# Graph network on one core: which engine adds the late turns' sums to the node tiles

## The chip, the cores and the metric

The kernel runs on one core of a Trainium2 chip. The metric is the device time of one launch in microseconds, the median of several runs. The profile page and the trace come from one further execution under the hardware profiler; their times count from the start of its span.

## The reference

What is computed, cut to what matters: 100000 nodes with 32 features, 50000 edges sorted by destination.

```python
h = relu(layernorm(x))
e = concat([h[src], h[dst], edge_attr])            # 50000 x 96
v = relu(e @ W1 + b1) @ W2 + b2                    # 50000 x 32
x = x + maximum(segment_max(v, dst), h)
h = relu(layernorm(x))
x = x + segment_sum(h[src], dst) / maximum(deg, 1)
```

## The kernel before, in words

**Sizes.** The edges are cut into J = 49 groups of 8 chunks of 128 edges (392 chunks). The nodes are cut into 196 tiles of 512 nodes; in the buffer `nodes` a tile is 128 partitions times TW = 128 f32. Since the edges are sorted by destination, a walk through chunks and tiles together needs 592 steps, each one pair of a chunk and a tile: M = 74 turns of 8 steps, two halves (f = 0 and 1) of four steps (q = 0 to 3).

**Phases.** In the first, VectorE prepares tables (which chunk and which tile each step has), then normalises the nodes; meanwhile GpSimd gathers the rows of the destinations. In the second, GpSimd gathers the rows of the sources and the network runs for each edge group; a running maximum goes to `running_max` in DRAM. In the third, GpSimd gathers from `running_max` (line 576, recorded at line 534 with all its gathers), 8 gathers a group, at most three groups ahead of VectorE (`best_ready`), VectorE works out the edge values of group j, and all engines do turn j - 1 of the segment sum. Groups 0 to 48 thus carry turns 0 to 47; turn 48 follows without a group. Turns 48 to 73 come after the last group. They are the late turns: 26 turns, of which the last has one half, so 51 halves (`late_halves`, line 341).

**A half turn of the sum.** VectorE makes four picks, each a 128x512 matrix of zeros and ones (lines 730 and 974: `node_of` is compared with one column of `rel`). ScalarE brings the four chunks' values into `step_rows` (lines 1212 and 1240), after reading a word of steps. TensorE makes 48 matmuls into one PSUM bank (line 1345). The bank is then added to four node tiles of 128x128. Up to turn 47 VectorE adds straight from PSUM (line 970). In the late turns ScalarE first copies the bank to `sums_out` in SBUF (line 1237), which frees the bank for TensorE, and VectorE adds from there (line 988). The semaphore `added` counts the additions: each waits for the one before, ScalarE's copy for the half of the turn before, and SyncE's stores of the output for pairs of finished groups. Two steps of a half can share a tile, hence the order.

**Order around the change.** VectorE's late loop (lines 1054 to 1068) is written out: in half k it makes the four picks for the next turn's same half, each followed by one addition of half k - 1. So additions run one half behind.

**Where a tile lies.** An addition's address comes from a register. `tile_words` holds one word for each half, four tile numbers in it (packed by VectorE in the preparation, lines 656 to 664). `tile_word` (line 330) loads such a word into a register of the asking engine; `tile_in` (line 337) takes one number out. VectorE loads 32 words ahead of the third phase (two for each of turns 46 and 47, and the first KEPT = 28 halves of the late turns, lines 958 and 959) and one more in each later half (line 1066). GpSimd has no work after its last gather.

**Other lines that rows name.** GpSimd's first instructions are four small iotas, two affine_selects of 128x128 f32 (lines 523 and 525, behind VectorE's memsets of lines 593 and 594) and two iotas of 196 and 512 elements a partition (lines 527 and 528). Before the gathers of the second phase it waits for SyncE's first 26 stores of `x_plus_h` (line 395; the wait is line 560), before those of the third for the stores of `running_max`, for the indices (line 570) and for `low_out` (line 571). Line 315 is the load of a word of steps, line 332 that of a word of tiles, line 980 the register operations of a late addition's address, line 654 the ORs that pack the step words.

Of the kernel before, what the change touches and what calls it, by code (L numbers as in the profile page):

```python
# [8 lines left out]
I32 = mybir.dt.int32  # L9
U32 = mybir.dt.uint32  # L10
ALU = mybir.AluOpType
# [7 lines left out]
NB = 8  # L19
# [4 lines left out]
HALF = 4  # L24
# [10 lines left out]
def gnn_kernel(nc, x, src, dst, edge_attr, W1, b1, W2, b2, out):  # L35
# [10 lines left out]
    J = -(-E // GE)  # L46
# [4 lines left out]
    NT = -(-N // TILE)  # L51
# [16 lines left out]
    KEPT = 28  # L68
# [3 lines left out]
    assert NT <= 256 and HALF == 4  # L72
# [9 lines left out]
    with ExitStack() as ctx:  # L82
        def sb(name, shape, dt=F32):
            return ctx.enter_context(nc.sbuf_tensor(name, shape, dt))
# [15 lines left out]
        tile_words = sb("tile_words", [1, 2 * M], U32)  # L100
# [229 lines left out]
        def tile_word(eng, t, f):  # L330

            _, v = nc.values_load_multi_w_load_instructions(  # L332
                tile_words[0:1, 2 * t + f:2 * t + f + 1], engines=(eng.engine,), min_val=0, max_val=(1 << 31) - 1,
                skip_runtime_bounds_check_because="the word was packed from four tiles")
            return v[0]

        def tile_in(word, q):
            v = word >> (8 * min(q, 2)) & 255 if q else word & 255
            return (v + (word >> 24) if q == 3 else v).with_bounds(min_val=0, max_val=NT - 1)
# [177 lines left out]
        def _(pool):  # L517
# [13 lines left out]
            def gather(rows, table, index, j, landed):  # L531
                for k in range(NB):
                    c = j * NB + k
                    pool.indirect_dma_start(  # L534
                        rows(k), None, table,
                        bass.IndirectOffsetOnAxis(ap=index[:, c:c + 1], axis=0)).then_inc(landed, 16)
# [34 lines left out]
            pool.wait_ge(low_out, 16)  # L571
            for j in range(J):
                r, i = j % RING, j // RING
                if j >= RING:
                    pool.wait_ge(best_ready, j - RING + 1)
                gather(lambda k: rows2[r][:, k, :], cand_dram, idx, j, gathered2[r])

        @block.vector
        def _(dve):
            chain = [0]  # L580

            def link(ins):
                chain[0] += 1
                ins.then_inc(prep, 1)
                dve.wait_ge(prep, chain[0])
# [55 lines left out]
            for k in range(NB):  # L641
# [3 lines left out]
            a_row, step_bits = (before.rearrange("p j c -> p (j c)")[0:1, k * STEPS:(k + 1) * STEPS].bitcast(I32).rearrange(  # L645
                "a (m r) -> a m r", r=NB) for k in range(2))
            link(dve.tensor_copy(a_row, a_b[0:1, :].rearrange("a (m r) -> a m r", r=NB)))
            link(dve.tensor_tensor(step_bits, a_row, a_row[:, :, 0:1].to_broadcast([1, M, NB]), ALU.subtract))
            for n in range(1, NB):
                ins = dve.tensor_scalar(step_bits[:, :, n], step_bits[:, :, n], FIELD + (n - 1) * BITS, None,  # L650
                                        ALU.logical_shift_left)
            link(ins)
            for n in range(1, NB):
                link(dve.tensor_tensor(step_bits[:, :, 0] if n < NB - 1 else steps[:, :],
                                       a_row[:, :, 0] if n == 1 else step_bits[:, :, 0], step_bits[:, :, n], ALU.bitwise_or))
            t_q = before.rearrange("p j c -> p (j c)")[0:1, 0:STEPS].bitcast(I32).rearrange("a (m q) -> a m q", q=HALF)
            link(dve.tensor_copy(t_q, t_b[0:1, :].rearrange("a (m q) -> a m q", q=HALF)))
            link(dve.tensor_tensor(t_q[:, :, 3], t_q[:, :, 3], t_q[:, :, 2], ALU.subtract))
            for q in range(1, HALF):
                ins = dve.tensor_scalar(t_q[:, :, q], t_q[:, :, q], 8 * q, None, ALU.logical_shift_left)  # L660
            link(ins)
            for q in range(1, HALF):
                link(dve.tensor_tensor(t_q[:, :, 0] if q < HALF - 1 else tile_words[:, :].bitcast(I32), t_q[:, :, 0],
                                       t_q[:, :, q], ALU.bitwise_or))
# [293 lines left out]
            words_ahead = {t: [tile_word(dve, t, f) for f in range(2)] for t in (J - 3, J - 2)}  # L958
            late_words = [tile_word(dve, t, f) for t, f in late_halves()[:KEPT]]

            def add_tile(t, f, q, word, last_words):
                if last_words:
                    v = cols(nodes, tile_in(last_words[f], q) * TW, TW)
                    dve.lower_ap(v)
                if q == 0:
                    dve.wait_ge(sum_ready[f], t + 1)
                used(dve, added, t * NB + (f * HALF + q))
                if not last_words:
                    v = cols(nodes, tile_of(word, t, f * HALF + q, NT) * TW, TW)
                dve.tensor_tensor(v, v, sum_ps[f][:, q * TW:(q + 1) * TW], ALU.add).then_inc(added, 1)  # L970
# [7 lines left out]
            def place_of(k, q):  # L978
                v = cols(nodes, tile_in(late_words[k], q) * TW, TW)
                dve.lower_ap(v)  # L980
                return v

            def add_at(k, q, v):
                t, f = late_halves()[k]
                if q == 0:
                    dve.wait_ge(sums_copied[f], t - (J - 2))
                dve.wait_ge(added, t * NB + f * HALF + q)
                dve.tensor_tensor(v, v, sums_out[f][:, q * TW:(q + 1) * TW], ALU.add).then_inc(added, 1)  # L988

            def sum_turn(i, halves=2):  # L990
                first = isinstance(i, int) and i == 0
                last_words = words_ahead[i - 1] if isinstance(i, int) and i - 1 in words_ahead else None
                word = None if first or last_words else step_word(dve, i - 1)
                for f in range(2):
                    if first:
                        picks(i, f, rel, pick2_ready)
                    else:
                        picks(i, f, rel, pick2_ready, lambda q: add_tile(i - 1, f, q, word, last_words), f < halves)
                    yield
# [54 lines left out]
            halves = late_halves()  # L1054
            for k, (t, f) in enumerate(halves):
                more = k + 2 < len(halves)
                if more:
                    dve.wait_ge(sum_ready[f], t + 1)
                for q in range(HALF):
                    place = place_of(k - 1, q) if k else None  # L1060
                    if more:
                        pick_at(t + 1, f * HALF + q)
                    if k:
                        add_at(k - 1, q, place)
                if k and k - 1 + KEPT < len(halves):
                    late_words.append(tile_word(dve, *halves[k - 1 + KEPT]))
            for q in range(HALF):
                add_at(len(halves) - 1, q, place_of(len(halves) - 1, q))
# [307 lines left out]
```

## Time and profile before

| | us |
|---|---|
| median of 3 runs | 1646.42 (1645.16 to 1647.25) |
| profiled execution | 1644.86 |
| its span | 1643.1 |
| VectorE busy | 1245.9 (76%) |
| GpSimd busy | 1127.8 (69%) |
| TensorE busy | 711.8 (43%) |
| ScalarE busy | 415.0 (25%) |

The time of an execution is its span and 1.8 us around it. Busy time counts only instructions that compute or, on GpSimd, prepare gathers; what an engine's queue does by itself (waits, register operations, loads of registers) has names that end in q, such as DVEq, and is shown apart. The bars of the page are the span in 40 slices, a digit for each, in tenths.

### The profile page before, as it was taken

Reading aid. Unit: us, or ns where it says so; the run is one execution under the profiler, and the core shown is the slowest. Engines: PE = TensorE matmul, PEld = TensorE weight load, DVE = VectorE, ACT = ScalarE, POOL = GpSimd, SP = SyncE. Lnnn points to the kernel's source line nnn. Section 1 sums busy time; section 2 is a strip of 40 time slices with the busy share of each in tenths; the row PEclk is TensorE's granted clock in tenths of the full one; section 3 lists DMA queues with packets and bytes.
Section 4 is the critical chain, followed back from the end, with each engine's and each line's share of the span. In section 5 each row is a group of like instructions: output and inputs, shape, how many; then the busy total and the mean of one; then the engine's idle time right before and its main releaser. Section 6 shows DMA issues by size and latency. Waiting matters only on the chain.

```text
span 1643.1 us, 34388 instructions
## 1 busy us (share of the span) xinstructions
PE 711.8 (43%) x8542; PEld 485.2 (30%) x8558; DVE 1245.9 (76%) x3617; ACT 415.0 (25%) x1281; POOL 1127.8 (69%) x1188
## 2 busy tenths in 40 slices
PE   4578876000043325656665554122323222222566
PEld 2323332000022213434443332122222222222565
DVE  8589997889983337776776776588877777777888
ACT  0000001553221112221221221233333333333555
POOL 7777777777777777777777774777777777777000
PEclk9999998555575568676767787555555555555555
DMA  4165000885233336666666666422222222222135
GB/s 51 45 176 136 14 14 19 211 208 139 55 71 71 67 67 117 117 117 116 117 120 113 119 117 123 101 52 52 52 52 52 52 52 52 52 51 51 52 116 147
DMA packets 467574, 143.90 MB, mean 88 GB/s; under 512 B 312537, under 2 KB 467259, under 8 KB 467504
## 3 DMA queue, kind: packets, MB, share of 16 engines
q1 hardware_dynamic: 395594, 109.59, 28.6%
q0 software_dynamic: 37632, 19.54, 9.1%
q10 hardware_dynamic: 34278, 14.16, 3.1%
q14 instruction: 65, 0.53, 0.1%
q8 instruction: 5, 0.08, 0.0%
HBM read 81.69 MB, written 61.48 MB: 87 GB/s over the span
## 4 chain that ended last, share of the span: by engine, by line
POOL 67%; issue 24%; DVE 5%; DMA 1%; DVEq 1%; PE 1%; ACT 0%; POOLq 0%; SPq 0%; ACTq 0%
POOL xs L534 23%; POOL edges L534 22%; POOL nodes L534 22%; DVE pick L974 2%; DVE nodes L988 2%; DMA edges<-in_dst 1%; DVEq L980 1%; DMA nodes<-x_and_last_edge,idx 0%; PE bank L1326 0%; DVEq L332 0%; DMA xs<-running_max,idx 0%; DVE pick L730 0%; DVE nodes L970 0%; PE bank L1309 0%; ACT nodes L1161 0%
## 5 line engine op out<-in xcount | busy, mean ns | idle before, releaser
L534 POOL DMA_INDIRECT xs<-running_max,idx x392 | 379.8, 969 | 138.3 <-issue 119.2
L534 POOL DMA_INDIRECT edges<-in_x,edges x392 | 374.7, 956 | 127.3 <-issue 124.7
L534 POOL DMA_INDIRECT nodes<-x_and_last_edge,idx x392 | 371.4, 948 | 123.4 <-issue 123.4
L1345 PE MATMUL bank<-step_rows,pick 128*128 128x32 bf16 x7056 | 211.5, 187 | 411.8 <-DVE pick L730 348.8
L1309 PE MATMUL bank<-nodes,scr 128*128 128x256 f32 x588 | 227.7, 545 | 230.5 <-DVE nodes L825 197.2
L1345 PEld LDWEIGHTS bank<-step_rows,pick 128*128 128x128 bf16 x7056 | 200.1, 104 | 423.5 <-ACT step_rows L1212 231.8
L1309 PEld LDWEIGHTS bank<-nodes,scr 128*128 128x128 f32 x588 | 151.5, 274 | 303.8 <-issue 189.6
L730 DVE TENSOR_SCALAR pick<-node_of,edges 128x512 bf16<-128x512 f16 x592 | 175.7, 361 | 15.5 <-PE bank L1282 8.9
L1282 PE MATMUL bank<-pick,edges 128*128 128x512 bf16 x576 | 150.5, 384 | 44.1 <-DVE pick L730 42.4
L1326 PE MATMUL bank<-nodes,scr 128*128 128x256 f32 x196 | 82.4, 562 | 201.1 <-ACT nodes L1161 201.1
L730 DVE TENSOR_SCALAR pick<-node_of,rel 128x512 bf16<-128x512 f16 x392 | 139.2, 356 | 0.2
L970 DVE TENSOR_TENSOR nodes<-nodes,bank 128x128 f32 x384 | 109.7, 286 | 29.9 <-issue 13.0
L1326 PEld LDWEIGHTS bank<-nodes,scr 128*128 128x128 f32 x196 | 46.7, 263 | 233.7 <-ACT nodes L1161 227.5
L812 DVE TENSOR_REDUCE bank<-nodes 128x8 f32 (+1 forms) x48 | 20.5, 427 | 121.2 <-DMA nodes<-x_and_last_edge,idx 120.6
L1212 ACT ACTIVATE step_rows<-edges 128x96 bf16 x392 | 98.5, 283 | 13.1 <-issue 12.5
L1282 PEld LDWEIGHTS bank<-pick,edges 128*128 (+1 forms) x592 | 56.1, 97 | 137.0 <-issue 93.1
L1153 ACT ACTIVATE nodes<-nodes 128x8 int32 (+1 forms) x49 | 10.5, 214 | 274.6 <-DMA nodes<-x_and_last_edge,idx 274.6
L1017 DVE TENSOR_TENSOR bank<-xs,scr 128x256 f32<-128x256 f32 x49 | 21.3, 435 | 75.7 <-DMA xs<-running_max,idx 73.0
L974 DVE TENSOR_SCALAR pick<-node_of,rel 128x512 bf16<-128x512 f16 x196 | 68.3, 350 | 8.4 <-issue 6.1
L1097 ACT ACT_TABLE_LOAD x1 | 1.3, 1283 | 282.3 <-DVE bank L773 282.3
L1201 ACT ACTIVATE edges<-bank 128x256 f32 (+1 forms) x49 | 18.8, 384 | 171.2 <-DVE bank L1037 171.2
L988 DVE TENSOR_TENSOR nodes<-nodes,scr 128x128 f32 x204 | 58.3, 286 | 0.7
(171 smaller groups left out, 1175.9 us busy)
## 6 DMA issues: line engine op xcount, KB each, us to landing
x_h_gain_of_edge<-nodes SPq DMA_DIRECT2D x147, 128.0 KB, 2.8
scr<-x_h_gain_of_edge SPq DMA_DIRECT2D x49, 384.0 KB
x_and_last_edge<-scr ACTq DMA_DIRECT2D x48, 264.0 KB
nodes<-segment_masks SPq DMA_DIRECT2D x98, 128.0 KB
nodes<-in_x SPq DMA_DIRECT2D x48, 256.0 KB
out<-nodes SPq DMA_DIRECT2D x48, 256.0 KB
x_plus_h<-nodes SPq DMA_DIRECT2D x35, 256.0 KB, 2.3
nodes<-x_plus_h SPq DMA_DIRECT2D x35, 256.0 KB, 3.3
```

The source lines that it names most:

```text
L534: pool.indirect_dma_start(rows(k), None, table, bass.IndirectOffsetOnAxis(ap=index[:, c:c + 1], axis=0)).then_inc(landed, 16)
L730: ins = dve.tensor_scalar(pick[:, f, q, :], node_of[:, :], cols(table, i * NB + (f * HALF + q), 1), None, ALU.is_equal)
L812: dve.tensor_reduce(both[:, 0], XS, AX_X, ALU.add)
L970: dve.tensor_tensor(v, v, sum_ps[f][:, q * TW:(q + 1) * TW], ALU.add).then_inc(added, 1)
L974: ins = dve.tensor_scalar(pick[:, f, q, :], node_of[:, :], rel[:, t * NB + n:t * NB + n + 1], None, ALU.is_equal)
L988: dve.tensor_tensor(v, v, sums_out[f][:, q * TW:(q + 1) * TW], ALU.add).then_inc(added, 1)
L1017: dve.tensor_tensor(best, rows2[r], pk[u][:, :, 1], ALU.max).then_inc(best_ready, 1)
L1212: ins = act.activation(step_rows[:, f, q, :], cols(parts, chunk_of(word, f * HALF + q) * (3 * D), 3 * D), ACT.Copy)
L1282: ins = pe.matmul(t_ps[b][:, :], cols(mark, i * NB + (n - b * P), P), pick[:, f, q, :], start=begin and n == 0, stop=end and n == NB - 1)
L1309: ins = pe.matmul(hid_ps[:, w * EW:(w + 1) * EW], w1_sb[:, o, w, :], v, start=first and w == 0, stop=last and w == 1)
L1326: ins = pe.matmul(msg_ps, w2_sb[:, w, :], hid[:, w * EW:(w + 1) * EW], start=w == 0, stop=w == 1)
L1345: ins = pe.matmul(sum_ps[f][:, (q * H4 + h) * D:(q * H4 + h + 1) * D], pick[:, f, q, h * P:(h + 1) * P], step_rows[:, f, q, w * D:(w + 1) ...
```

## The change

The 204 additions of the late turns move from VectorE to GpSimd, behind its last gather. VectorE's late loop only makes picks, with the same wait for the sum of the turn before. GpSimd loads 26 words, one for each late turn, ahead of its first gather of the third phase and behind the waits there, and keeps them in registers. The words change their form: one for each turn with eight fields (a first tile of 9 bits and seven differences of 3 bits), packed with the same seven shifts and seven ORs as the step words, in place of one for each half with four tile numbers. VectorE still makes the additions of turns 46 and 47 from such words (two loads).

```diff
-        tile_words = sb("tile_words", [1, 2 * M], U32)
+        tile_steps = sb("tile_steps", [1, M], I32)
...
-        def tile_word(eng, t, f):
+        def tile_word(eng, t):
 
             _, v = nc.values_load_multi_w_load_instructions(
-                tile_words[0:1, 2 * t + f:2 * t + f + 1], engines=(eng.engine,), min_val=0, max_val=(1 << 31) - 1,
-                skip_runtime_bounds_check_because="the word was packed from four tiles")
+                tile_steps[0:1, t:t + 1], engines=(eng.engine,), min_val=0, max_val=(1 << FIELD + (NB - 1) * BITS) - 1,
+                skip_runtime_bounds_check_because="the word was packed from these fields")
             return v[0]
 
-        def tile_in(word, q):
-            v = word >> (8 * min(q, 2)) & 255 if q else word & 255
-            return (v + (word >> 24) if q == 3 else v).with_bounds(min_val=0, max_val=NT - 1)
+        def tile_in(word, n):
+            first = word % (1 << FIELD)
+            more = word // (1 << FIELD + (n - 1) * BITS) if n else 0
+            return (first + (more % (1 << BITS) if n < NB - 1 else more) if n else first).with_bounds(min_val=0, max_val=NT - 1)
+
+        def tile_at(eng, word, n):
+            v = cols(nodes, tile_in(word, n) * TW, TW)
+            eng.lower_ap(v)
+            return v
...
             pool.wait_ge(low_out, 16)
+            pool.wait_ge(table_ready, 1)
+            tiles_of_turn = {t: tile_word(pool, t) for t in range(J - 1, M)}
             for j in range(J):
...
                 gather(lambda k: rows2[r][:, k, :], cand_dram, idx, j, gathered2[r])
+
+            for t, f in late_halves():
+                for q in range(HALF):
+                    v = tile_at(pool, tiles_of_turn[t], f * HALF + q)
+                    if q == 0:
+                        pool.wait_ge(sums_copied[f], t - (J - 2))
+                    pool.wait_ge(added, t * NB + f * HALF + q)
+                    pool.tensor_tensor(v, v, sums_out[f][:, q * TW:(q + 1) * TW], ALU.add).then_inc(added, 1)
...
+            dve.tensor_copy(tile_bits[:, :, 0], t_b[0:1, :].rearrange("a (m r) -> a m r", r=NB)[:, :, 0])
+                ins = dve.tensor_scalar(tile_bits[:, :, n], step_bits[:, :, n], -1.0, float(n), ALU.mult, ALU.add)
...
-            halves = late_halves()
-            for k, (t, f) in enumerate(halves):
-                more = k + 2 < len(halves)
-                if more:
-                    dve.wait_ge(sum_ready[f], t + 1)
+            for t, f in late_halves()[:-2]:
+                dve.wait_ge(sum_ready[f], t + 1)
                 for q in range(HALF):
-                    place = place_of(k - 1, q) if k else None
-                    if more:
-                        pick_at(t + 1, f * HALF + q)
-                    if k:
-                        add_at(k - 1, q, place)
-                if k and k - 1 + KEPT < len(halves):
-                    late_words.append(tile_word(dve, *halves[k - 1 + KEPT]))
-            for q in range(HALF):
-                add_at(len(halves) - 1, q, place_of(len(halves) - 1, q))
+                    pick_at(t + 1, f * HALF + q)
```

## Rows read from the trace of the kernel before

**Rows 1.** The page: GpSimd's busy tenths in 40 slices, and the chain by engine

```profile
POOL 7777777777777777777777774777777777777000
...
POOL 67%; issue 24%; DVE 5%; DMA 1%; DVEq 1%; PE 1%; ACT 0%; POOLq 0%; SPq 0%; ACTq 0%
```

**Rows 2.** Waits of GpSimd in the third phase: us in total, times, longest

```profile
POOL xs L534 <- issue: 119.2, 391, 0.3
```

**Rows 3.** The chain that ended last, around the third phase's start: start us, us

```profile
1018.68 0.50 issue
1019.18 0.95 POOL xs L534
...
1020.43 0.94 POOL xs L534
```

**Rows 4.** Timeline of the tail's start and of its end: start us, us, engine

```profile
1517.20 0.95 POOL L534 DMA_INDIRECT xs<-running_max,idx  x1 [0.30 <-issue]
...
1533.54 0.60 ACT L1237 ACTIVATE scr<-bank 128x512 f32<-128x512 f32 x1 [1.45 <-PE bank L1345]
1533.67 1.14 DVE L974 TENSOR_SCALAR pick<-node_of,rel 128x512 bf16<-128x512 f16 x4
...
1533.90 2.92 PE L1345 MATMUL bank<-step_rows,pick 128*128 128x32 bf16 x96 [0.40 <-DVE pick L730]
...
1635.32 4.41 DVE L988 TENSOR_TENSOR nodes<-nodes,scr 128x128 f32 x13
```

**Rows 5.** Groups of instructions of the tail, 1533.5 to 1640

```profile
L974 DVE TENSOR_SCALAR pick<-node_of,rel 128x512 bf16<-128x512 f16 x196 | 68.3, 350 | 8.4 <-issue 6.1 <-PE bank L1345 0.8
...
L988 DVE TENSOR_TENSOR nodes<-nodes,scr 128x128 f32 x204 | 58.3, 286 | 0.7
L1240 ACT ACTIVATE step_rows<-edges 128x96 bf16 x196 | 39.8, 273 | 0.1
```

**Rows 6.** Timeline of two picks, with an addition between, in the tail

```profile
1634.13 0.35 DVE L974 TENSOR_SCALAR pick<-node_of,rel 128x512 bf16<-128x512 f16 x1
...
1634.60 0.35 DVE L974 TENSOR_SCALAR pick<-node_of,rel 128x512 bf16<-128x512 f16 x1
```

**Rows 7.** Waits of the tail, 1533.5 to 1640

```profile
ACT scr L1237 <- DVE nodes L988: 37.4, 48, 1.5
```

**Rows 8.** Register loads on two queues; GpSimd's last wait but one

```profile
L332 DVEq TENSOR_LOAD <-tile_words x32: 299/308/554, 1020.5 to 1031.2; - x32
...
L315 ACTq TENSOR_LOAD <-steps x74: 273/282/612, 1043.4 to 1632.7; - x74
...
L570 POOLq EVENT_SEMAPHORE  x1: 676/676/676, 1017.7 to 1017.7; - x1
```

**Rows 9.** Timeline of GpSimd's first instructions, with what released one

```profile
1.70 0.17 DVE L594 MEMSET edges<- 128x128 f32 x1
...
2.04 0.29 POOL L523 TENSOR_SCALAR_AFFINE_SELECT edges<-edges 128x128 f32<-128x128 f32 x1 [0.79 <-DVE edges L594]
...
2.53 0.30 POOL L527 IOTA edges<- 128x196 int32 x1
2.78 0.58 POOL L528 IOTA edges<- 128x512 int32 x1
```

**Rows 10.** Register operations for the places of the late additions

```profile
L980 DVEq FUSED_REGOPS  x204: 57/57/184, 1535.5 to 1639.1; - x102
```

**Rows 11.** A chained OR of the table; GpSimd's and SyncE's queues to 420 us

```profile
L654 DVE TENSOR_TENSOR nodes<-nodes 1x74 int32<-1x74 int32 x6 | 1.7, 283 | 0.2
...
L560 POOLq EVENT_SEMAPHORE  x1: 43/43/43, 400.0 to 400.0; - x1
...
L395 SPq DMA_DIRECT2D x_plus_h<-nodes x35: 378/379/410, 289.1 to 418.3; - x35
```

**Rows 12.** Gathers from 60 to 270 us, and from 300 to 390

```profile
L534 POOL DMA_INDIRECT edges<-in_x,edges x166 | 158.4, 954 | 53.2 <-issue 53.2
...
L534 POOL DMA_INDIRECT edges<-in_x,edges x72 | 68.1, 946 | 22.0 <-issue 22.0
```

More of the change, by code:

```diff
@@ L9 @@
 I32 = mybir.dt.int32
-U32 = mybir.dt.uint32
 ALU = mybir.AluOpType
@@ L67, in gnn_kernel @@
     FIELD, BITS = 9, 3
-    KEPT = 28
     assert D == Q and IN == 3 * D and HID == 2 * D and TAIL % NB == 0 and 0 < TP < P and J % 2 == 1
@@ L71, in gnn_kernel @@
     assert 32 <= FULL and J < M and J <= P and STEPS <= 2 * 512 and STEPS % 2 == 0 and DFIRST < J
-    assert NT <= 256 and HALF == 4
     assert C <= 1 << FIELD and NB <= 1 << BITS and STEPS - NB + HALF >= C + NT - 1
@@ L643, in _ @@
             ins.then_inc(hot_ready, 1)
-            a_row, step_bits = (before.rearrange("p j c -> p (j c)")[0:1, k * STEPS:(k + 1) * STEPS].bitcast(I32).rearrange(
-                "a (m r) -> a m r", r=NB) for k in range(2))
+            a_row, step_bits, tile_bits = (
+                before.rearrange("p j c -> p (j c)")[0:1, k * STEPS:(k + 1) * STEPS].bitcast(I32).rearrange(
+                    "a (m r) -> a m r", r=NB) for k in range(3))
             link(dve.tensor_copy(a_row, a_b[0:1, :].rearrange("a (m r) -> a m r", r=NB)))
@@ L648, in _ @@
             link(dve.tensor_tensor(step_bits, a_row, a_row[:, :, 0:1].to_broadcast([1, M, NB]), ALU.subtract))
+            dve.tensor_copy(tile_bits[:, :, 0], t_b[0:1, :].rearrange("a (m r) -> a m r", r=NB)[:, :, 0])
             for n in range(1, NB):
-                ins = dve.tensor_scalar(step_bits[:, :, n], step_bits[:, :, n], FIELD + (n - 1) * BITS, None,
-                                        ALU.logical_shift_left)
+                ins = dve.tensor_scalar(tile_bits[:, :, n], step_bits[:, :, n], -1.0, float(n), ALU.mult, ALU.add)
@@ L652, in _ @@
             link(ins)
[L653 to L658, printed above, removed]
@@ L659, in _ @@
-            for q in range(1, HALF):
-                ins = dve.tensor_scalar(t_q[:, :, q], t_q[:, :, q], 8 * q, None, ALU.logical_shift_left)
+            for bits in (step_bits, tile_bits):
+                for n in range(1, NB):
+                    ins = dve.tensor_scalar(bits[:, :, n], bits[:, :, n], FIELD + (n - 1) * BITS, None,
+                                            ALU.logical_shift_left)
             link(ins)
-            for q in range(1, HALF):
-                link(dve.tensor_tensor(t_q[:, :, 0] if q < HALF - 1 else tile_words[:, :].bitcast(I32), t_q[:, :, 0],
-                                       t_q[:, :, q], ALU.bitwise_or))
+            for bits, first, table in ((step_bits, a_row[:, :, 0], steps), (tile_bits, tile_bits[:, :, 0], tile_steps)):
+                for n in range(1, NB):
+                    link(dve.tensor_tensor(bits[:, :, 0] if n < NB - 1 else table[:, :],
+                                           first if n == 1 else bits[:, :, 0], bits[:, :, n], ALU.bitwise_or))
@@ L957, in _, with add_tile @@
             dve.wait_ge(y_in, 16 * YEARLY)
[L958 to L964, printed above, removed]
+            tiles_of_turn = {t: tile_word(dve, t) for t in range(J - 3, J - 1)}
+            def add_tile(t, f, q, word):
+                known = isinstance(t, int) and t in tiles_of_turn
+                if known:
+                    v = tile_at(dve, tiles_of_turn[t], f * HALF + q)
                 if q == 0:
@@ L967, in add_tile @@
                 used(dve, added, t * NB + (f * HALF + q))
-                if not last_words:
+                if not known:
                     v = cols(nodes, tile_of(word, t, f * HALF + q, NT) * TW, TW)
@@ L976, in pick_at @@
                     ins.then_inc(pick2_ready[f], 1)
[L978 to L988, printed above, removed]
             def sum_turn(i, halves=2):
                 first = isinstance(i, int) and i == 0
-                last_words = words_ahead[i - 1] if isinstance(i, int) and i - 1 in words_ahead else None
-                word = None if first or last_words else step_word(dve, i - 1)
+                known = isinstance(i, int) and i - 1 in tiles_of_turn
+                word = None if first or known else step_word(dve, i - 1)
                 for f in range(2):
@@ L997, in sum_turn @@
                     else:
-                        picks(i, f, rel, pick2_ready, lambda q: add_tile(i - 1, f, q, word, last_words), f < halves)
+                        picks(i, f, rel, pick2_ready, lambda q: add_tile(i - 1, f, q, word), f < halves)
                     yield
```

## The prediction

> **What bounds the kernel now.** I read the page first, for who is busy where [rows 1]. GpSimd is busy in 37 of the 40 slices and then not at all; its gathers make up two thirds of the chain that ended last, and "issue", the 0.3 us between them, most of the rest. So the run is two things after another: a GpSimd queue until about 1518 us, then a tail without GpSimd. The waits [rows 2] show that in the third phase it was held by nothing but its own issue time: 391 gaps of at most 0.3 us, so only the first of its 392 gathers waited for anybody. The chain there [rows 3] shows the release: the last running_max store lands at 1018.68, the first gather starts at 1019.18, and from then on one gather starts every 1.25 us. Whatever is put between that landing and the first gather moves the whole third phase by as much.
>
> The tail is read from the timeline [rows 4]. The last gather is issued at 1517.20; groups 47 and 48 drain; the first copied sum of the late turns is done at 1533.54 + 0.60 = 1534.14; the last VectorE addition ends at 1635.32 + 4.41 = 1639.73, and stores fill the last 3.4 us. That is 105.6 us for 51 halves, 2.07 each. Who sets this pace? [Rows 5]: VectorE makes 196 picks and 204 additions. Four picks in a row take 1.14 us, 0.26 from start to start [rows 4]; a pick with an addition takes 0.47 [rows 6], so a half needs 1.88 on VectorE alone, and the word loads between the early ones make up the rest. TensorE needs 2.92 / 2 = 1.46 per half [rows 4] and ScalarE 0.60 + 0.81 = 1.41 (39.8 us for 49 halves of rows). The waits of this stretch [rows 7] agree: ScalarE's copies wait 37.4 us for VectorE's additions. VectorE bounds the tail.
>
> **The change, part by part.** (a) VectorE loses 204 additions and 51 late word loads. Left are 4 x 0.26 = 1.05 us per half, under TensorE's 1.46. If additions cost nothing, the loop for one half (sums 1.46, copy 0.60, rows 0.81, and some 0.3 for four hand-overs: 3.17 us in every two halves) would set 1.58 per half, or 51 x 1.58 = 81 us in place of 105.6.
>
> (b) GpSimd gets 26 word loads, behind its waits for the candidates, the indices and low_out, ahead of the first gather of the third phase. VectorE's 32 loads of the same kind started between 1020.5 and 1031.2 [rows 8], 0.345 us apart with a duration of 0.308. ScalarE's queue does one in 0.282; with the same gap GpSimd's would be 0.31 apart (bounds: 0.28 and 0.345, so 7.3 to 9.0 us for 26). I take 26 x 0.31 = 8.1 us. Nothing hides them: they stand in program order behind a wait that ends at 1017.7 + 0.68 = 1018.4 [rows 8], and the queue behind never catches up because it is issue-bound. So +8.1 us on the path. VectorE's own loads lay in its wait for the first gathered group, so taking most of them away gives nothing back.
>
> (c) GpSimd gets 204 additions of 128x128 f32 with two operands in SBUF, each waiting for the one before through "added". No row shows such an addition on GpSimd, so I build it from its early rows [rows 9]. An affine_select of the same 128x128 f32, one input, takes 0.294. The two iotas, 196 and 512 wide, take 0.297 and 0.577: 0.89 ns an element. A second operand read at that rate adds 128 x 0.89 = 0.11: 0.41 us. The restart: VectorE's memset ends at 1.70 + 0.17 = 1.87 and the affine_select that waits for it starts at 2.04, 0.17 later. A chained addition therefore comes every 0.41 + 0.17 = 0.58 us. The bounds are 0.294 + 0.03 (one-input price, restarting as VectorE's 13 last additions do: 4.41 / 13 = 0.34 apart at 0.30 each), which is under the 1.58 per half of (a), and, above, the additions taking turns with the picks (first rival). I take 0.58, because both its parts are GpSimd's own rows of this shape. So 204 x 0.58 = 118.3 us from 1534.14, ending at 1652.5 instead of 1639.7: +12.7 us. The copies and sums keep up: they need 1.58 per half and GpSimd 2.32. ScalarE's wait for "added" is now a wait for GpSimd, and behind it in its queue stand the rows of the next sum; with 0.7 us a half to spare they are never what GpSimd waits for.
>
> The GPSIMD Engine Reference of the Trainium skill (3.1) has a two-input elementwise operation at about 2.6 cycles of 1.2 GHz an element, since the two reads share a port. By it the data part is 0.28 instead of 0.23, the pace 0.63, and the sum some 10 us longer, an estimate from that page.
>
> (d) Register work. For the addresses of its 204 additions VectorE's queue ran 204 fused register operations of 0.057 us [rows 10] and some plain ones, ahead of each addition's wait, so beside the work before. GpSimd's form, from a word of eight fields, has a shift or division, a remainder, a sum and a scaling; at most 5 x 0.057 = 0.29 us, which fits under the 0.58 of the addition before. I take nothing; if its queue does not run ahead, it is up to 204 x 0.29 = 59 us.
>
> (e) The table. In come 22 short VectorE operations (a copy, 7 multiply-adds, 7 shifts, 7 chained ORs), at the 0.28 of a chained OR of this length at most 6.2 us; out go 8 on the tile words, for which I credit nothing. Cover: GpSimd is in its gathers then and first asks for VectorE's work at 400.0, where its wait takes 0.043 [rows 11]. It asks for the 26th of 35 stores of x plus h, which go out evenly from 289.1 to 418.3: the 26th at 289.1 + 25 x 3.8 = 384. That leaves 16 us for its landing and for a delay of up to 6.2, so nothing is added; without this cover up to 6.2 would be.
>
> Sum: 8.1 + 12.7 = +20.8 us. The profiled execution took 1644.9 (span 1643.1), 1.6 under the median of 1646.4. So 1665.7 for an execution like it, 1667 against the median. With the second operand at half or one and a half times its 0.11 us the additions come 0.53 to 0.63 apart, and the forecast's own range is 1657 to 1677.
>
> **Rivals.** First, **picks and additions take turns.** A pick moves 512 elements in 0.26 us from start to start, while an addition takes 0.47 - 0.26 = 0.21 for 128 [rows 4, 6]: the pick handles several elements at a time. If neither engine can work while the other does, a pair takes 0.26 + 0.41 = 0.67 with the restart hidden behind the pick, 2.68 per half: 49 x 2.68 + 2 x 2.32 = 136 us, +30.4, with the loads 1685; with the restart outside, 0.84 a pair and 1718. Against it: GpSimd's gathers took 0.954 us on average from 60 to 270 us, the time of VectorE's first 592 picks, and 0.946 from 300 to 390, without any [rows 12]. But a gather is not an addition with two operands in SBUF, so this is weak evidence. Between picks that come in a burst of 1.1 us per 2.3, and additions that leave 0.17 of each 0.58 free, much of this would be absorbed. SBUF — State Buffer in the Trainium skill (Who interferes with whom) has exactly this rule, an exclusive lock on a shared pair of ports for the whole instruction; by it the time is this rival's.
>
> Second, on the other side, **GpSimd restarts at once.** At the tail's end VectorE restarts within 0.03 us; if the 0.17 is mostly the hand-over from another engine, and the second read is free, an addition comes every 0.32 to 0.40, the loop of (a) decides at 1.58 per half, and the tail ends at 1534.14 + 81 = 1615: -25 + 8 = -17, 1630. The point of balance is (1639.73 - 8.1 - 1534.14) / 204 = 0.478 us per addition; under 0.46 it is faster by over 0.2%. The one-input 0.294 plus the full 0.17 is 0.46 and lies right there.
>
> Third, **the change's loads do not count** (they overlap the waits, or the gathers catch up): then only the tail, 1659. The program order and the 391 issue gaps speak against it.
>
> **How the numbers follow.** A measurement of this kernel tells about 0.2%, 3.3 us, from no change. Forecast 0.48; taking turns, with register work not hidden, 0.24; additions near the balance of 0.478, 0.12, of which 0.08 lie within 0.2%; fast restart 0.13; loads off the path 0.03. Faster: 0.13 and 0.03 of the balance case, 0.16. Same 0.08. Slower 0.76. The range leaves out the far end of the fast rival and of the first one: 1642 to 1690.
>
> **What would show it.** Right: the first gather of the third phase 8 us after the landing of the last running_max store, with 26 loads between; the last gather near 1525; additions on GpSimd of about 0.4 us starting 0.58 apart; ScalarE's copies waiting for GpSimd for about 0.9 us a half; VectorE busy about half of the tail. The first rival shows as additions or picks longer when they meet, and a shorter spacing of the last additions, after the last pick, than of the ones before. The second shows as copies that wait for TensorE and a spacing under 0.46. The forecast is wrong if the tail from the first copy to the last addition is under 110 us or over 130, or if the third phase does not move.

## The result, and the profile after

The changed kernel took 1668.2 us, median of 4 runs (1663.5 to 1670.7), the kernel before 1645.8 (4 runs, 1645.1 to 1647.3): ratio 1.0132, interval 1.0108 to 1.0156, so +22.4 us. The forecast was +20.8, and 1667. Its profiled execution, the shortest of the four, took 1663.5, span 1661.7: 18.6 over the span before. The parts below are read against that 18.6.

The page of the changed kernel: span, busy times, VectorE's and GpSimd's busy tenths, the chain by engine and by line.

```profile
span 1661.7 us, 34117 instructions
...
PE 712.6 (43%) x8558; PEld 482.4 (29%) x8558; DVE 1241.9 (75%) x3427; ACT 414.8 (25%) x1281; POOL 1219.5 (73%) x1392
...
DVE  8589998889983357767776764688887877888885
...
POOL 7777777777777777777777772777777777774886
...
POOL 70%; issue 23%; POOLq 3%; DMA 1%; DVE 1%; PE 0%; ACT 0%; DVEq 0%; SPq 0%; ACTq 0%
POOL xs L537 23%; POOL edges L537 22%; POOL nodes L537 22%; POOL nodes L589 4%; POOLq L341 2%; DMA edges<-in_dst 1%; POOLq L329 0%; DMA nodes<-x_and_last_edge,idx 0%; PE bank L1313 0%; DVE pick L741 0%; DMA xs<-running_max,idx 0%; PE bank L
```

VectorE's line of the page of the kernel before:

```profile
DVE  8589997889983337776776776588877777777888
```

Against [rows 1], GpSimd's bar now ends in 4886 in place of 7000: it is the busier of the two in the tail. VectorE's bar ended in 888 before the change and ends in 885 after it, although VectorE lost 204 additions. That is the first thing that doesn't fit the forecast's "busy about half of the tail". The 3% of POOLq in the chain are new as well; two of the three are the register operations of the additions' addresses (line 341). Whether these cost anything is settled by an experiment below.

**The start of the third phase.** The chain that ended last, from the landing of the last running_max store (start us, us):

```profile
1016.89 0.61 POOLq L329
...
1025.44 0.29 POOLq L329
1025.73 0.73 issue
1026.47 0.94 POOL xs L537
```

And what GpSimd's queue runs by itself: word loads, register operations of the tile addresses, the closing drain; then SyncE's drain (durations are ns min/median/max, then first and last start).

```profile
L329 POOLq TENSOR_LOAD <-tile_steps x26: 284/292/606, 1016.9 to 1025.4; - x26
...
L341 POOLq FUSED_REGOPS  x204: 96/215/240, 1506.7 to 1653.8; - x102
...
L79 POOLq DRAIN  x1: 7122/7122/7122, 1654.4 to 1654.4; - x1
...
L79 SPq DRAIN  x1: 13/13/13, 1657.2 to 1657.2; - x1
```

The landing is at 1016.9 (1018.7 in [rows 3]), then 26 loads of 292 ns (median), one every 0.34 us on average, then the first gather at 1026.47. From landing to gather it is now 9.6 us, where [rows 3] has 0.5: +9.1.

**The tail.** Its timeline: the last gather, the first additions, a stretch with picks and additions, the four picks of one half behind a wait for TensorE, the last six additions.

```profile
1520.73 0.94 POOL L537 DMA_INDIRECT xs<-running_max,idx  x1 [0.30 <-issue]
...
1537.56 2.49 POOL L589 TENSOR_TENSOR nodes<-nodes,scr 128x128 f32 x4 [15.89 <-ACT scr L1224]
...
1538.72 11.05 DVE L984 TENSOR_SCALAR pick<-node_of,rel 128x512 bf16<-128x512 f16 x24 [0.58 <-PE bank L1332]
...
1540.21 4.50 POOL L589 TENSOR_TENSOR nodes<-nodes,scr 128x128 f32 x8 [0.15 <-POOL nodes L589]
...
1549.98 1.88 DVE L984 TENSOR_SCALAR pick<-node_of,rel 128x512 bf16<-128x512 f16 x4 [0.22 <-PE bank L1332]
...
1651.67 3.18 POOL L589 TENSOR_TENSOR nodes<-nodes,scr 128x128 f32 x6
```

Groups of instructions by line and form, from 1541 to 1660:

```profile
L589 POOL TENSOR_TENSOR nodes<-nodes,scr 128x128 f32 x199 | 94.9, 477 | 19.2 <-POOL nodes L589 3.7
L984 DVE TENSOR_SCALAR pick<-node_of,rel 128x512 bf16<-128x512 f16 x187 | 87.8, 531 | 17.6 <-PE bank L1332 17.6
```

And the wait that sets the tail's pace, 1538 to 1662:

```profile
ACT scr L1224 <- POOL nodes L589: 48.1, 48, 1.6
```

ScalarE's copies wait for GpSimd's additions, 48.1 us in 48 times, where [rows 7] has 37.4 for VectorE's. The 204 additions run from 1537.56 to 1654.85, 117.3 us, or 0.575 each; the forecast said 118.3 at 0.58. But the terms inside differ. An addition is busy for 0.455 us, not 0.41, and the next starts 0.533 after it (the last six: 3.18 = 5 x 0.533 + 0.455 + 0.06 for one longer gap). So the restart is 0.08, not 0.17. And the pick, 350 ns on average in [rows 5], has become 531.

The same 18.6 us as a sum: the landing came 1.8 earlier and the gathers of the third phase, first start to last start, took 494.3 instead of 498.0; loads +9.1; last gather to first addition 16.8 against 16.9 to the first copy; additions 117.3 against 105.6, +11.7; from the last addition to the end of the span 6.85 against 3.33, +3.5. That is -1.8 - 3.7 + 9.1 - 0.1 + 11.7 + 3.5 = 18.7. The two negative terms belong to gathers and stores that the change doesn't touch, and they differ between profiled executions: the kernel before with an edit behind its last gather, the third experiment, has 493.4. The last term was in no step of the forecast.

### The profile page after: what moved, and what is told of

It is laid out like the page before. It is cut to its first block, busy times and chain, and to the rows that moved or that the text cites. A ratio compares the mean times of both kernels' runs of the same rounds, so it can differ in the third digit from the quotient of the medians.

```text
span 1661.7 us, 34117 instructions
## 1 busy us (share of the span) xinstructions
PE 712.6 (43%) x8558; PEld 482.4 (29%) x8558; DVE 1241.9 (75%) x3427; ACT 414.8 (25%) x1281; POOL 1219.5 (73%) x1392
## 4 chain that ended last, share of the span: by engine, by line
POOL 70%; issue 23%; POOLq 3%; DMA 1%; DVE 1%; PE 0%; ACT 0%; DVEq 0%; SPq 0%; ACTq 0%
POOL xs L537 23%; POOL edges L537 22%; POOL nodes L537 22%; POOL nodes L589 4%; POOLq L341 2%; DMA edges<-in_dst 1%; POOLq L329 0%; DMA nodes<-x_and_last_edge,idx 0%; PE bank L1313 0%; DVE pick L741 0%; DMA xs<-running_max,idx 0%; PE bank L1296 0%; DVE nodes L980 0%; ACT nodes L1148 0%; DMA running_max<-nodes 0%
## 5 line engine op out<-in xcount | busy, mean ns | idle before, releaser
L741 DVE TENSOR_SCALAR pick<-node_of,rel 128x512 bf16<-128x512 f16 x392 | 140.9, 361 | 0.1
L589 POOL TENSOR_TENSOR nodes<-nodes,scr 128x128 f32 x204 | 97.7, 479 | 35.5 <-ACT scr L1224 15.9
L984 DVE TENSOR_SCALAR pick<-node_of,rel 128x512 bf16<-128x512 f16 x196 | 91.0, 526 | 18.2 <-PE bank L1332 18.2
```

The lines of the kernel that those rows point to most:

```text
L589: pool.tensor_tensor(v, v, sums_out[f][:, q * TW:(q + 1) * TW], ALU.add).then_inc(added, 1)
L741: ins = dve.tensor_scalar(pick[:, f, q, :], node_of[:, :], cols(table, i * NB + (f * HALF + q), 1), None, ALU.is_equal)
L984: ins = dve.tensor_scalar(pick[:, f, q, :], node_of[:, :], rel[:, t * NB + n:t * NB + n + 1], None, ALU.is_equal)
```

## The experiments

Every ratio is against the kernel before, run on the same chip. "Tail" is from the start of the first late addition to the end of the last. In the kernel before the first one starts 1.7 us behind the first copy, so its tail by this measure is 1639.73 - 1535.84 = 103.9, and not the 105.6 above:

```profile
1535.84 0.28 DVE L988 TENSOR_TENSOR nodes<-nodes,scr 128x128 f32 x1
```

### The changed kernel once more

> The changed kernel as it is, for a time beside the others of this call. Every theory: 1.011 to 1.015 of the kernel before, and the first to the last addition on GpSimd takes 117.3 us again.

1665.8 against 1642.2, ratio 1.0146 (1.0131 to 1.0162), tail 117.1 us. Its additions have 452/456/896 ns (minimum, median, maximum). The gains of the others are reckoned from this 1.0146. The first comparison's 1.0132 would make each of them 0.0014, or 2.3 us, smaller.

### The word loads ahead of the waits

```diff
+            pool.wait_ge(table_ready, 1)
+            tiles_of_turn = {t: tile_word(pool, t) for t in range(J - 1, M)}
             for u in range(SLOTS):
                 pool.wait_ge(cand_out[u], 16 * (TURNS - u))
...
             pool.wait_ge(low_out, 16)
-            pool.wait_ge(table_ready, 1)
-            tiles_of_turn = {t: tile_word(pool, t) for t in range(J - 1, M)}
```

> The changed kernel with its 26 word loads on GpSimd moved ahead of the waits for the candidates, where GpSimd is idle for some 15 us. Theory: the loads lie on the path (26 x 0.33 = 8.6 us between the last running_max landing and the first gather), so the first gather comes 0.5 us after the landing and the run is 8 to 9 us shorter than the changed kernel, about 1659 to 1660. Rival (the gathers catch up, or the loads only displace a wait): within 2 us of the changed kernel, 1667.

1655.9, ratio 1.0094 (1.0078 to 1.0111), tail 117.2. The chain of this kernel at the phase's start:

```profile
1016.24 1.71 DMA running_max<-nodes
1018.21 0.94 POOL xs L537
```

The gather starts 0.3 us behind the landing; the loads had run from 983.3 to 992.3, in GpSimd's wait. The ratio falls by 0.0052, 8.5 us (by 0.0038, 6.2 us, from the first comparison's 1.0132), and in the profile the stretch from landing to gather by 9.3. The loads stood on the path, and the rival by which they don't count falls.

### The kernel before, with GpSimd kept to the end

In the kernel before, GpSimd waits behind its last gather for the last addition and then clears one column of a spare tile.

```diff
+            pool.wait_ge(added, (M - 1) * NB + HALF)
+            pool.memset(mark_end[:, :], 0.0)
```

> The kernel before, with one thing added: after its last gather GpSimd waits for the last addition of VectorE and then clears one column of a buffer of its own. Theory: the closing drain of GpSimd's queue takes some 6.6 us after GpSimd's last instruction (7.1 in the changed kernel, beginning 0.49 before its last addition ended), so the last addition is followed by 6.7 to 7 us instead of 3.4 and the run is 3.3 us longer, 1649. Rival: the drain only waits for GpSimd's own transfers, long finished; then it is short here and the run is 1646.

1645.2, ratio 1.0021 (1.0009 to 1.0032): +3.4 us for an instruction of 98 ns. GpSimd's and SyncE's lines in this kernel:

```profile
L579 POOL MEMSET mark_end<- x1: 98/98/98, 1636.9 to 1636.9; 128x1 f32 x1
...
L82 POOLq DRAIN  x1: 6723/6723/6723, 1636.8 to 1636.8; - x1
...
L82 SPq DRAIN  x1: 13/13/13, 1639.9 to 1639.9; - x1
```

The same two lines in the kernel before:

```profile
L82 POOLq DRAIN  x1: 21945/21945/21945, 1502.8 to 1502.8; - x1
...
L82 SPq DRAIN  x1: 13/13/13, 1642.8 to 1642.8; - x1
```

SyncE has the last store's landing at 1639.9, and the span ends at 1643.8, 0.2 after GpSimd's drain (1636.8 + 6.7 = 1643.6). In the kernel before the drain ends at 1502.8 + 21.9 = 1524.7, which is 6.6 after the last gather (1517.20 + 0.95 [rows 4]) and under the tail. In the changed kernel it is 1654.4 + 7.1 = 1661.5, 6.6 after the last addition, when SyncE had been done since 1657.2. So with GpSimd's work the last of this launch, its closing drain lies on the path. Why the drain takes this long, no run shows.

### No late picks

VectorE still waits for each late sum and signals, but makes no late pick. The kernel leaves out the late picks' part of the result: the late sums come from whatever `pick` held.

```diff
-                for q in range(HALF):
-                    pick_at(t + 1, f * HALF + q)
+                dve.sem_inc(pick2_ready[f], 1)
```

> The changed kernel without VectorE's 196 picks of the late turns (left out of the computation: TensorE uses the picks of the turn before again; the semaphores are raised as before). Theory: picks and additions take turns at something, and the additions pay little: without picks every half takes 2.20 us like the undisturbed ones now, so the first to the last addition takes 112 us instead of 117.3 and the run is 5 us shorter. By the first rival of the prediction in full (the picks cost each addition their whole time) the additions would be far faster, under 100 us. By no interference at all: 117 us as now.

1659.9, ratio 1.0115 (1.0099 to 1.0132), tail 112.2. GpSimd's additions in this kernel:

```profile
L589 POOL TENSOR_TENSOR nodes<-nodes,scr x204: 452/453/461, 1538.1 to 1649.9; 128x128 f32 x102
```

All 204 take 452 to 461 ns. Undisturbed, a half takes 3 x 0.533 + 0.605 = 2.20, with one more wait instruction (for the copy) in the longer gap, and 51 x 2.20 = 112.2. The picks cost GpSimd's additions 5 us of the 117. They don't set the pace: the chain of additions does.

### The last two halves on VectorE

```diff
-            for t, f in late_halves():
+            for t, f in late_halves()[:-2]:
...
+            for t, f in late_halves()[-2:]:
+                for q in range(HALF):
+                    v = tile_at(dve, last_words[t], f * HALF + q)
...
+                    dve.tensor_tensor(v, v, sums_out[f][:, q * TW:(q + 1) * TW], ALU.add).then_inc(added, 1)
```

> The changed kernel with the additions of the last two halves (8 of 204) given back to VectorE, which has no picks left then. Theory: GpSimd's closing drain of 6.6 us then starts some 4.5 us earlier and runs beside VectorE's 8 additions (2.7 us) and the last stores (3.4 us): about 1.8 us from the faster additions and 2.5 to 4 us from the hidden drain, 4 to 6 us shorter than the changed kernel, about 1663. Rival (the drain costs nothing by itself): 1.8 us shorter at most.

1659.5, ratio 1.0108 (1.0092 to 1.0125), 0.0038 or 6.2 us under the first experiment's, 0.0024 or 3.9 us under the first comparison's. In the profiles the time from the first late addition to the end of the span falls from 124.1 to 119.7 us, by 4.4. The two drains:

```profile
L79 POOLq DRAIN  x1: 7122/7122/7122, 1653.8 to 1653.8; - x1
...
L79 SPq DRAIN  x1: 13/13/13, 1660.2 to 1660.2; - x1
```

GpSimd's drain ends at 1653.8 + 7.1 = 1660.9, SyncE's at 1660.2: with the last two halves on VectorE all but 0.7 us of the drain lies beside the rest of the work. VectorE's additions at the end also come faster (0.34 [rows 4] against 0.53). The expectation was 4 to 6 us, and the three readings lie about there.

### No chain, no registers

Fixed tiles in place of the words' (the 26 loads and all register operations go), and no wait for the addition before, but for the first and the last eight. The sums go to other tiles than they should; what the kernel leaves out is the place and the order of the additions.

```diff
-                    v = tile_at(pool, tiles_of_turn[t], f * HALF + q)
+                    n = (t - (J - 1)) * NB + f * HALF + q
+                    n = n if n < NT else NT + n % (HALF - 1)
+                    v = nodes[:, n * TW:(n + 1) * TW]
...
-                    pool.wait_ge(added, t * NB + f * HALF + q)
+                    if n >= NT or t == J - 1 and f == q == 0:
+                        pool.wait_ge(added, t * NB + f * HALF + q)
```

> The changed kernel with GpSimd's additions at fixed tiles in rising order (so into wrong tiles), without the waits on the addition before and without the 26 word loads. Theory: of the 0.533 us from start to start within a half, 0.455 is the addition and 0.078 the wait for its end and the start after it; without the wait they follow each other at once or overlap a little, as the two affine_selects at the start (0.24 apart at 0.29 each), so 0.40 to 0.45 apart, and the tail becomes 4 x 0.43 = 1.7 us per half, near the pace of sums and copies. Rival: the pace is that of GpSimd's queue (0.22 us of register operations each), not of the chain; then fixed tiles bring it far lower, but so they would in the run with wide additions.

1635.8, ratio 0.9965 (0.9950 to 0.9980), tail 95.4. This kernel's additions and picks:

```profile
L591 POOL TENSOR_TENSOR nodes<-nodes,scr x204: 448/501/897, 1531.7 to 1626.7; 128x128 f32<-128x128 f32 x102
...
L986 DVE TENSOR_SCALAR pick<-node_of,rel x196: 343/541/547, 1531.2 to 1621.1; 128x512 bf16<-128x512 f16 x196
```

Its timeline in mid-tail:

```profile
1559.52 6.57 DVE L986 TENSOR_SCALAR pick<-node_of,rel 128x512 bf16<-128x512 f16 x14
...
1559.88 6.52 POOL L591 TENSOR_TENSOR nodes<-nodes,scr 128x128 f32<-128x128 f32 x14
```

Now both engines always have work, and both come every 6.57 / 14 = 0.47 us: fourteen picks and fourteen additions in the same 6.6 us, one of each in turn. Behind the last pick two additions follow without a wait and without a pick beside them:

```profile
1621.86 0.87 POOL L591 TENSOR_TENSOR nodes<-nodes,scr 128x128 f32<-128x128 f32 x2
```

With 0.46 for the second, they start 0.41 apart (so does one other pair of this trace; elsewhere a pick lies between). The pick's own spacing is 0.26 [rows 4], so neither engine alone would set 0.47; the one holds the other up. I had expected 0.40 to 0.45 and 1.7 us a half, which is what the additions alone would give; with the picks it is 1.87. But a pair is also far under 0.26 + 0.41 = 0.67, the first rival's price: 0.2 us of each pair's work lies side by side even at full load. The pick is stretched much more (0.26 to 0.47) than the addition (0.41 to 0.47). The chain of this kernel in its last eight additions, which keep the wait for `added` but have no pick beside them and no register operation:

```profile
1622.87 0.46 POOL nodes L591
1623.34 0.07 issue
1623.40 0.46 POOL nodes L591
1623.87 0.07 issue
1623.94 0.46 POOL nodes L591
```

Again 0.53 from start to start. In the changed kernel each addition has a register operation of 215 ns ahead of it, and the spacing is the same 0.533 (the last six additions above). So the register work is free. The wait for the engine's own addition leaves 0.08 us idle, not 0.17, and makes the spacing 0.12 longer than the 0.41 without it.

### One wide addition a half

One addition of 128x512 into four neighbouring fixed tiles, no loads, no register operations. Here too the sums go to other tiles than they should.

```diff
-                for q in range(HALF):
...
+                n = min((t - (J - 1)) * NB + f * HALF, NT - 1)
+                v = nodes[:, n * TW:(n + HALF) * TW]
...
+                pool.tensor_tensor(v, v, sums_out[f][:, :], ALU.add).then_inc(added, HALF)
```

> The changed kernel with one addition of 128x512 in place of four of 128x128, at fixed tiles (so into wrong tiles), with its wait on the addition before, without the 26 word loads. It measures GpSimd's price per element: by the prediction's 1.78 ns an element 0.455 + 384 x 0.00178 = 1.14 us; by 2.6 cycles of 1.2 GHz, 2.17 ns, 1.29 us. Either way GpSimd is no longer the bound, the tail goes by the loop of sum, copy and rows at 1.5 to 1.6 us per half, and the first to the last addition takes 77 to 82 us.

1643.7, ratio 1.001 (1.000 to 1.002), tail 104.5. I had expected a much shorter tail, and was wrong. The additions and picks of this kernel:

```profile
L587 POOL TENSOR_TENSOR nodes<-nodes,scr x51: 1261/1370/1659, 1525.9 to 1629.1; 128x512 f32<-128x512 f32 x51
...
L982 DVE TENSOR_SCALAR pick<-node_of,rel x196: 338/341/1370, 1525.3 to 1626.4; 128x512 bf16<-128x512 f16 x196
```

The wide addition's shortest, 1261 ns, less the 452 of a narrow one, over 384 elements: 2.11 ns an element, against the 0.89 + 0.89 = 1.78 of the prediction. So the data part of 128 elements is 0.27 us and 0.18 are fixed (452 less 270). The GPSIMD Engine Reference of the Trainium skill (3.1) has 2.6 cycles of 1.2 GHz, 2.17 ns, an element for two inputs; the run agrees.

What I missed is in the second line. Most picks take 341 ns, but 48 of the 196 take 1352 to 1370, the duration of an addition. One such pair:

```profile
1560.85 1.37 POOL L587 TENSOR_TENSOR nodes<-nodes,scr 128x512 f32<-128x512 f32 x1 [0.69 <-ACT scr L1222]
...
1561.01 1.36 DVE L982 TENSOR_SCALAR pick<-node_of,rel 128x512 bf16<-128x512 f16 x1
```

A pick that starts behind a wide addition is held until that one ends. For VectorE a half is then three picks of 0.26 and 1.28 from the start of the held one to the next, 2.07, and 51 x 2.07 = 105.6, near the measured 104.5. The wide addition took GpSimd off the bound (it waits for ScalarE's copy, 0.69 us here), but the tail fell only from 117.1 to 104.5, no further than in the kernel before, since one pick in four is held for nearly the whole of an addition.

### Picks from PSUM

The changed kernel, but VectorE reads its late picks' input from a PSUM bank that holds a copy of `node_of` in f32.

```diff
-                ins = dve.tensor_scalar(pick[:, f, q, :], node_of[:, :], rel[...], None, ALU.is_equal)
+                ins = dve.tensor_scalar(pick[:, f, q, :], banks[2][:, :], rel[...], None, ALU.is_equal)
...
+            dve.tensor_copy(banks[2][:, :], node_of[:, :]).then_inc(x2_ready, 1)
```

> The changed kernel with VectorE's late picks reading the node numbers from a PSUM bank (an f32 copy made once ahead of the late turns) in place of SBUF. Theory: picks and additions shut each other out because a pick in its fast form reads SBUF through what GpSimd needs. A pick from PSUM does not: it is slower by itself (512 elements one at a time, some 0.6 to 0.7 us), but its duration is then the same beside an addition as without, and the additions take 0.455 us and come 0.533 apart with none longer, while VectorE sets the tail at 2.3 to 2.7 us per half. Rival (any two instructions of the two engines on SBUF exclude each other, the write of the pick too): picks and additions still alternate, with picks of very different lengths, and a half takes 4 x (0.6 + 0.46) = over 4 us.

1686.8, ratio 1.0265 (1.0235 to 1.0295), tail 133.7. This kernel's additions and picks:

```profile
L589 POOL TENSOR_TENSOR nodes<-nodes,scr x204: 453/454/461, 1544.1 to 1677.3; 128x128 f32 x102
...
L984 DVE TENSOR_SCALAR pick<-bank,rel x196: 743/744/751, 1544.3 to 1672.7; 128x512 bf16<-128x512 f32 x196
```

The pick from PSUM takes 744 ns, one starts every 0.658 (196 from 1544.3 to 1672.7), and VectorE sets the pace, 4 x 0.658 = 2.63 a half. What matters is the spread: though VectorE now writes picks to SBUF for most of the tail, no addition is longer than 461 ns and no pick longer than 751. In the changed kernel additions reach 894 and the picks have 339/608/649. So it isn't enough that both engines are busy: the hold-up comes with picks that read f16 from SBUF (type and place changed together here, so this run can't say which of the two does it). SBUF — State Buffer in the Trainium skill (Who interferes with whom) has an exclusive lock on a shared pair of ports for the length of an instruction; the strict alternation, the picks of 1370 ns and their absence here agree with it. The price of a pair doesn't, if the length is counted from start to start: 0.47 measured, 0.67 by that count.

### Words of a turn, but VectorE adds

The kernel before with the changed kernel's words (one a turn), taken apart by masks and shifts, and all 28 loads ahead of the third phase's work on VectorE. GpSimd has nothing in the tail.

```diff
-            words_ahead = {t: [tile_word(dve, t, f) for f in range(2)] for t in (J - 3, J - 2)}
-            late_words = [tile_word(dve, t, f) for t, f in late_halves()[:KEPT]]
+            turn_words = {t: tile_word(dve, t) for t in range(J - 3, M)}
...
-                if k and k - 1 + KEPT < len(halves):
-                    late_words.append(tile_word(dve, *halves[k - 1 + KEPT]))
```

> The kernel before with VectorE's additions as they are, but with the change's form of words (one for a turn, eight fields, taken apart by shifts and masks): all 26 are loaded ahead of the third phase and none in the late halves. Theory: the 23 loads in the late halves cost the tail 2.07 - 1.88 = 0.19 us per half on average, 9 us of 105.6; without them it takes 96 us and the run is 8 to 9 us faster than before, 0.995 of it. Rival: the longer register work for eight fields sets the pace of VectorE's queue (over 0.47 us for a pick and an addition), and the gain is lost; then 1.000 or slower.

1636.7, ratio 0.9967 (0.9955 to 0.9979): 5.4 us faster than the kernel before, so this version beats both kernels. I had expected 8 to 9 us, which lies outside the interval (3.4 to 7.4); the tail gained more than the whole run did. It is 96.5 us against 103.9 before. Its register operations:

```profile
L977 DVEq ALU_OP  x382: 40/45/46, 1538.0 to 1634.5; - x191
L977 DVEq FUSED_REGOPS  x204: 65/67/67, 1538.1 to 1634.6; - x102
```

And ScalarE's wait for the additions:

```profile
ACT scr L1232 <- DVE nodes L985: 30.1, 48, 0.9
```

The pair of pick and addition comes every 0.465 us as in [rows 6], so the 7.4 us of the tail are put down to the 23 loads that VectorE made among its late halves, 0.32 each. The form of the words and the packing changed with them. Where the other 2 us of the run went is open. The wait of [rows 7] falls from 37.4 to 30.1.

### Loads early, and the last four halves on VectorE

The second experiment's loads with the fifth's split, at four halves.

> The changed kernel with both removable costs removed: the 26 loads ahead of the waits, and the additions of the last four halves on VectorE. Theory: 8 to 9 us from the loads, and from the end 4 x 2.28 = 9.1 us of GpSimd's additions plus 6.85 replaced by some 6 us of VectorE's additions plus 3.4, so 6 to 7 us: together 14 to 15 us under the changed kernel, 1.005 to 1.006 of the kernel before, and no further, since the tail's pace of 2.3 us against 2.07 per half stays.

1652.5, ratio 1.0054 (1.0035 to 1.0072). As expected (1.005 to 1.006). Both avoidable costs of the change are gone: 3.2 us from the last addition to the end. What is left is the slow chain on GpSimd, a tail of 114.3 against 103.9.

## Why the prediction was right, and where not

**What bounds the kernel**: right. The third phase moved by what was put between landing and first gather, and ScalarE's copies wait for the additions before and after.

**(a) VectorE's relief**: right that it doesn't bind, but it isn't busy for half of the tail only: 87.8 us of the 119 from 1541 to 1660 go into 187 picks, 531 ns each, as each may be held by an addition.

**(b) The loads**: right in place, somewhat small in size: 26 x 0.31 = 8.1 against +9.1 in the profile and 8.5 by the ratios (6.2 from the first comparison). The average spacing of 0.34 is that of VectorE's loads, the upper bound of the prediction; the duration of 0.292 lies between ScalarE's 0.282, which I took, and VectorE's 0.308.

**(c) The additions**: the sum came out right (118.3, measured 117.3 and 117.1), its terms did not, and that it agrees so closely is luck. The step "0.41 + 0.17" put the second operand at 0.89 ns an element and took the restart from a hand-over between two engines. Measured: 0.455 + 0.08, 0.07 more once in four for the wait on the copy, and 0.025 for picks in the way: 0.455 + 0.078 + 0.018 + 0.025 = 0.576. Too little work and too long a restart cancelled. The rate for two inputs of the GPSIMD Engine Reference of the Trainium skill (3.1) was the better one, 2.17 ns against the 2.11 measured, but set on my restart it gave 0.63, and that was further off than my 0.58.

**(d) Register work**: right. It takes 215 ns and costs nothing, since 0.53 between additions is the same without it. It runs while the addition before does: one lies at 1649.96 to 1650.18 and the addition ahead of its own at 1650.00 to 1650.45. So it lies beside an addition wherever the chain of the profile lists it.

**(e) The table**: right. GpSimd's gathers around 400 us follow each other with 0.30 us between them in the changed kernel too, so its wait for the stores of x plus h is as short as in [rows 11].

**The closing drain**: missed, +3.5 us. It is a term that the prediction did not have. I took the last stores' 3.4 us for the end in both kernels. With it the terms as measured are 8.5 to 9.1 for the loads, 11.7 and 3.5, so 23.7 to 24.3; the first comparison gave +22.4 and the repeat 0.0146 x 1642 = 24.0. In the profiled execution the earlier landing and the shorter gather queue took 5.5 us off, more than the drain added. So the total of +20.8 is near the measured one with the right path, one term too few and (b) somewhat small.

**The rivals.** Taking turns was rejected as a forecast and is real as a mechanism: at full load picks and additions alternate strictly. Its price was too high even there, 0.67 a pair in the prediction and 0.47 in the run without the chain. In the changed kernel it costs 5 us, not 18 (the rival's 30.4 less the forecast's 12.7). The prediction's reason, that bursts of picks and free time between additions would absorb much of it, fits: VectorE waits for TensorE anyway and bears most of it, 531 in place of 350 ns a pick. The early gathers of [rows 12] said nothing of it, although they ran beside picks. "GpSimd restarts at once" was half true: the restart is 0.08, but the second input wasn't free; the 0.533 stays above the balance of 0.478. That the loads don't count is refuted by the second experiment.

## What to carry to other kernels

Price an operation on an engine that has never run it by its fixed part, its rate for that number of inputs and its restart behind itself, each from the nearest row, and look at the restart of an engine behind its own work, not behind another's. When work goes to an engine that was done early, count what that engine still has to do after its last instruction, and whether its loads fall between a wait and the first thing behind it. Before moving work off the engine that bounds a stage, look for what that engine does there besides the work: here 23 register loads out of the way gave 5.4 us, and the move cost 22 to 24.

## What the runs showed that I had not expected

GpSimd's closing drain ends 6.6 us after its last instruction in the profile of every run, whether that was a gather, an addition of 128x128 or a memset of one column. A short pick can be held for nearly the whole of a wide addition, 1370 in place of 341 ns. Picks and narrow additions alternate when both engines always have work, and yet a pair takes only 0.47 us. And 26 register loads cost the same 0.34 us each on GpSimd's queue as on VectorE's [rows 8].
